# A transposing DMA in place of TensorE transposes for the rounded feed-forward values

## The chip, the cores and the metric

The kernel runs on one core of one Trainium2 chip. The metric is the device time of one execution in microseconds; lower is better. A core has TensorE (PE in the profile), VectorE (DVE), ScalarE (ACT), GpSimd (POOL) and SyncE (SP), which here only issues DMAs. Each engine works through its own instructions in order; they meet through semaphores.

## The reference, cut to what matters

The input x is [16, 128, 256]. A mixing layer (a causal convolution along the last axis of products of the normalised x with a context, contracted with the same context) is added to x, and then a feed-forward layer whose activations are rounded to integers of at most 127 and whose weights are rounded to -1, 0 or 1:

```python
def bit_linear(x, w, b):
    gamma_x = jnp.clip(jnp.max(jnp.abs(x), axis=-1, keepdims=True), 1e-05, None)
    scale_x = 127.0 / gamma_x
    x_dq = jnp.clip(jnp.round(x * scale_x), -128.0, 127.0) / scale_x
    ...
    return jnp.einsum('bsd,hd->bsh', x_ste, w_ste) + b
gate = jax.nn.silu(bit_linear(x, gate_w, gate_b))
val = bit_linear(x, val_w, val_b)
return bit_linear(gate * val, out_w, out_b)
```

`gate * val` has 1024 columns. Its rounded values are called hq here; the last `bit_linear` contracts them over those 1024 columns, so TensorE needs them with the columns on partitions (hqT).

## The kernel before

The 2048 rows of x are cut into 16 tiles of 128 rows x 256 columns. All engines run a software pipeline: `pipeline` calls `step(t)` for t = -3 to 15 and then `drain()`. In step t the engines work on several tiles at once: tile t+3 is centred and normalised (`centre1`, `square1`, `normalise1`), tile t+1 gets its products kv on GpSimd, tile t is convolved in four units on TensorE (`conv`, f32) and multiplied by the context on VectorE (`product`), tile t-1 is mixed, centred and rounded to xq (`mix`, `centre2`, `scale_x`, `quantise_x`), tile t-2 goes through the gate and value matmuls, silu and their product (`gate_val`, `silu`, `hidden`), and tile t-3 is rounded to hq, transposed and projected (`quantise_hidden`, `transpose_hq`, `evacuate_hqT`, `project`). The order on each engine is written out by hand in `step` and `drain`; there is no scheduler.

The part that is changed, for tile t-3 in step t:

- ScalarE (L467, `quantise_hidden`) computes hq = hid * inv_h + ROUND_BITS in f32. The constant is such that the rounded integer sits in the lower two bytes of the f32 in a form that reads as a bfloat16 (`hq16`).
- TensorE (L931, `transpose_chunks`) transposes the eight 128 x 128 blocks of those bfloat16 halves into the PSUM bank o_bank. This stands behind unit 2 of `conv` and ahead of the second half of `gate_val`.
- ScalarE (L473, `evacuate_hqT`) reads the bank as int16, takes the offset off and writes hqT as bfloat16. This stands behind `centre2(t-1)`.
- TensorE (L943, `project`) multiplies hqT by the output weights w_t into o_bank, in eight matmuls, behind unit 3 of `conv`. Behind it on TensorE stand `transpose_xq(t-1)` (L897), unit 0 of the next tile's `conv`, and `gate_val` (L917).
- VectorE (L698, `result`) scales o_bank and adds the residual; SyncE stores it (L283).

Other names used below: L441 is `silu`, L478 and L482 are `centre1`, L502 and L506 are `centre2`, L340 is the reciprocal square root on GpSimd, L644 to L655 are `scale_x` on VectorE (range_x, quant_x), L512 is `quantise_x`, L462 evacuates the transposed v, L434 makes the ternary weights w_t from w_clip. SyncE issues in each step the store of tile t-4 (L283), in even steps three loads of the next two tiles (L266, L270, L271), and the Toeplitz block (L279) once all four units of `conv` are done. The buffers hq, hqT and inv_h are single, hid is double.

Of the kernel before, what the change touches and what calls it, by code (L numbers as in the profile page):

```python
# [29 lines left out]
TILES = D // NH  # L30
P = 128
HALVES = L // P
PAIRS = B * NH * NH
UNIT = 512
HIDDEN = 4 * L
# [14 lines left out]
def build(nc, x_d, c_d, ct_d, toep_d, skip_d, gw_d, vw_d, ow_d, bias_d, ob_d,  # L50
# [4 lines left out]
    with ctx:  # L55
        def sb(name, shape, dt=f32):
            return ctx.enter_context(nc.sbuf_tensor(name, shape, dt))

        def sem(name):
            return ctx.enter_context(nc.semaphore(name))  # L60
# [31 lines left out]
        hq = sb("hq", [P, HIDDEN])  # L92
        hqT = sb("hqT", [P, HIDDEN], bf16)
# [52 lines left out]
        o16 = o_bank[:, :].bitcast(bf16)  # L146
        oi16 = o_bank[:, :].bitcast(i16)
# [73 lines left out]
        inv_h_ready = sem("inv_h_ready")  # L221
        hq_ready = sem("hq_ready")
        hqT_in_psum = sem("hqT_in_psum")
# [8 lines left out]
        def wait(eng, s, n):  # L232

            if n > 0:
                eng.wait_ge(s, n)
# [27 lines left out]
        def _(sp):  # L263
# [37 lines left out]

            def step(t, u, g, active):
                if active(t - 4):
                    store(t - 4, u)
                if u == 0 and active(t) and active(t + 4):
                    load_pair(g + 2)
                if active(t) and active(t + 2):
                    sp.wait_ge(y_ready, 4 * (t + 1))
                    load_toep(t + 2, u)
                if at(t, 0):  # L310

                    sp.wait_ge(rows_zeroed, 1)
                    sp.wait_ge(parts_split, 3)
                    for q in range(3):
                        for p in range(3):
                            r = 32 * q + p
                            sp.dma_start(bias_rows[r:r + 1, :].rearrange("o (a c) -> o a c", c=16),
                                         bias_parts[:, q, :]).then_inc(bias_ready, 16)

            def drain():  # L320
                for t in range(TILES - 4, TILES):
                    store(t, t % 2)
# [94 lines left out]
        def _(act):  # L417
# [46 lines left out]
            def quantise_hidden(t, u, n):  # L464
                act.wait_ge(inv_h_ready, t + 1)
                wait(act, hqT_in_psum, t)
                act.activation(hq[:, 0:n], hid[:, u, 0:n], ACT.Copy, bias=ROUND_BITS,  # L467
                               scale=inv_h[:, :]).then_inc(hq_ready, 1)

            def evacuate_hqT(t, n, bank16=oi16):  # L470
                act.wait_ge(hqT_in_psum, t + 1)
                wait(act, out_in_psum, t)
                act.activation(hqT[:, 0:n], bank16[:, 0:n], ACT.Copy, bias=-float(OFFSET))\  # L473
                   .then_inc(hqT_ready, 1)
# [46 lines left out]
            def step(t, u, g, active):  # L521
# [13 lines left out]
                if active(t - 3):  # L535
                    quantise_hidden(t - 3, 1 - u, HIDDEN)
# [4 lines left out]
                if active(t - 3):  # L541
                    evacuate_hqT(t - 3, HIDDEN)
# [27 lines left out]
            def drain():  # L570
                t, u = TILES - 1, (TILES - 1) % 2
                spread_parts(t - 1, 1 - u)
                evacuate_parts(t - 1, 1 - u)
                silu(t - 1, 1 - u, 0, g_bank)
                centre2(t, u)
                quantise_hidden(t - 2, u, HIDDEN)
# [4 lines left out]
                evacuate_hqT(t - 2, HIDDEN)  # L581
                evacuate_parts(t, u)
                silu(t, u, 0, g_bank)
                silu(t, u, 1, last_g_bank)
                quantise_hidden(t - 1, 1 - u, HIDDEN)
                evacuate_hqT(t - 1, HIDDEN, zi16)
                quantise_hidden(t, u, UNIT)
                evacuate_hqT(t, UNIT, zi16)
# [5 lines left out]
        def _(dve):  # L594
# [202 lines left out]
            def drain():  # L797
# [25 lines left out]
                dve.wait_ge(hqT_in_psum, t)  # L823
# [12 lines left out]
        def _(pe):  # L836
# [98 lines left out]
            def transpose_hq(t, bank16=o16):  # L935
                pe.wait_ge(hq_ready, t + 1)
                if bank16 is o16:
                    wait(pe, res_ready, t)
                transpose_chunks(bank16, range(HCH)).then_inc(hqT_in_psum, 1)

# [7 lines left out]
            def project(t):  # L948
                pe.wait_ge(hqT_ready, t + 1)
                project_chunks(o_bank, range(HCH)).then_inc(out_in_psum, 1)  # L950

            def step(t, u, g, active):
# [34 lines left out]
                if active(t - 3):  # L987
                    transpose_hq(t - 3)
# [12 lines left out]
            def drain():  # L1001
# [8 lines left out]
                transpose_hq(t - 2)  # L1010
# [17 lines left out]
                pe.wait_ge(hqT_ready, t + 1)  # L1028
# [63 lines left out]
```

## Time and profile before

| | us |
|---|---|
| median of 3 runs | 206.98 |
| their lowest and highest | 205.97, 207.36 |
| the profiled execution | 206.17 |
| its span in the trace | 204.6 |
| busy in the span: PE, DVE, POOL, ACT | 177.1, 163.0, 139.5, 134.2 |

The span goes from the first instruction to the last; 1.57 us of the execution lie around it. Busy time counts an engine's instructions; register work, branches, semaphores and the issuing of DMAs are left out. Ends of matmuls are modelled: back-to-back matmuls start closer together than their durations, so the distance between starts is what a matmul takes of TensorE. The trace splits an f32 matmul in two records. In a timeline, "[0.72 <-DVE x L631]" means that the engine sat idle for 0.72 us ahead of the row and that the instruction named ended the wait.

### The profile page before, as it was taken

How to read it: one execution, taken by the hardware profiler on the slowest of the kernel's cores; microseconds unless marked ns; L12 is line 12 of the kernel's file. 1: busy time of each engine (PE TensorE's matmuls, PEld its weight loads, DVE VectorE, ACT ScalarE, POOL GpSimd, SP SyncE). 2: the span in 40 equal slices, each digit the busy share in tenths (PEclk: the TensorE clock that was granted, in tenths of full speed). 3: DMA queues.
4: the chain of work that ended last, by engine and by line, in shares of the span. 5: the costliest groups of instructions: out<-in, count | busy, mean ns of one | idle time of the engine just before them, and what ended most of it. 6: DMA issues, size and time to landing. Idle time of an engine off the chain costs nothing.

```text
span 204.6 us, 3230 instructions
## 1 busy us (share of the span) xinstructions
PE 177.1 (87%) x828; PEld 97.8 (48%) x842; DVE 163.0 (80%) x391; ACT 134.2 (66%) x298; POOL 139.5 (68%) x134
## 2 busy tenths in 40 slices
PE   2980957797969999999999999999999999978753
PEld 2840522343535555555555555555555555545442
DVE  1044999687997888888888888888889898898382
ACT  4544648686967676767676767676766464646651
POOL 1559139997877888888888888888888796132000
PEclk9998599999999999999999999999999999999998
DMA  5999511400006000420042003300000100000001
GB/s 159 282 398 367 167 31 36 148 2 29 0 27 177 28 29 27 119 88 29 26 121 84 26 29 85 123 26 26 29 26 27 29 26 3 26 0 26 3 27 51
DMA packets 10530, 15.13 MB, mean 74 GB/s; under 512 B 2448, under 2 KB 6800, under 8 KB 10128
## 3 DMA queue, kind: packets, MB, share of 16 engines
q1 hardware_dynamic: 10512, 14.93, 23.0%
q8 instruction: 7, 0.11, 0.2%
q14 instruction: 11, 0.09, 0.1%
HBM read 12.79 MB, written 2.10 MB: 73 GB/s over the span
## 4 chain that ended last, share of the span: by engine, by line
POOL 53%; issue 26%; DMA 6%; PE 5%; DVE 4%; SPq 3%; ACT 1%; POOLq 1%; DVEq 0%; ACTq 0%
POOL kv L347 26%; POOL sum L360 9%; POOL rstd L340 7%; DMA w_raw<-in_ow 6%; POOL x_all L373 5%; POOL vc L366 5%; DVE w_sums L705 1%; PE y_a L861 1%; PE y_a L859 1%; DVE hid L674 1%; DVE hmax L680 1%; SPq L294 1%; SPq L279 1%; PE y_c L943 1%; PE o_bank L943 0%
## 5 line engine op out<-in xcount | busy, mean ns | idle before, releaser
L347 POOL TENSOR_TENSOR kv<-vT,ct_all 128x1024 f32<-128x1024 f32 x32 | 62.7, 1959 | 2.9 <-ACT vT L462 1.9
L360 POOL TENSOR_TENSOR sum<-prod 128x512 f32<-128x512 f32 x29 | 37.1, 1279 | 9.8 <-DVE prod L601 9.8
L340 POOL TENSOR_TENSOR rstd<-var,minus_half 128x1 f32<-128x1 f32 x32 | 18.7, 583 | 27.4 <-ACT squares L506 16.5
L441 ACT ACTIVATE silu_g<-g_bank,scales 128x512 f32<-128x512 f32 x31 | 21.2, 683 | 17.6 <-PE v_bank L925 17.6
L861 PE MATMUL y_a<-kv,toep 128*128 128x512 f32 x48 | 25.9, 622 | 1.5 <-DVE prod L601 1.2
L861 PE MATMUL y_b<-kv,toep 128*128 128x512 f32 x48 | 25.8, 620 | 0.5 <-DVE prod L601 0.5
L674 DVE SCALAR_TENSOR_TENSOR hid<-v_bank,scales,silu_g 128x512 f32<-128x512 f32 x31 | 23.1, 744 | 1.7 <-ACT silu_g L441 1.4
L617 DVE TENSOR_REDUCE sum<-sum 128x256 f32<-128x1024 f32 x16 | 19.5, 1220 | 4.9 <-POOL sum L360 4.8
L917 PE MATMUL g_bank<-w_t,xqT 128*128 128x512 bf16 x55 | 16.9, 379 | 3.8 <-DVE hid L674 2.3
L680 DVE TENSOR_REDUCE hmax<-hid 128x1 f32<-128x1024 f32 x16 | 19.4, 1210 | 0.1
L467 ACT ACTIVATE hq<-hid,inv_h 128x1024 f32<-128x1024 f32 (+1 forms) x16 | 17.9, 1119 | 1.4 <-DVE inv_h L692 1.4
L943 PE MATMUL o_bank<-w_t,hqT 128*128 128x256 bf16 x120 | 15.6, 273 | 2.8 <-ACT w_t L434 1.6
L917 PE MATMUL v_bank<-w_t,xqT 128*128 128x512 bf16 x58 | 17.6, 379 | 0.2
L366 POOL TENSOR_TENSOR vc<-v,c_all 128x256 f32<-128x256 f32 x16 | 11.7, 730 | 8.3 <-PE mix_bank L887 8.3
L859 PE MATMUL y_a<-kv,toep 128*128 128x512 f32 x32 | 17.2, 622 | 0.1
L943 PEld LDWEIGHTS o_bank<-w_t,hqT 128*128 128x128 bf16 x120 | 11.6, 98 | 11.9 <-issue 8.2
L861 PE MATMUL y_c<-kv,toep 128*128 128x512 f32 x32 | 16.7, 605 | 0.0
L601 DVE TENSOR_TENSOR prod<-y_b,ct_all 128x512 f32<-128x512 f32 x24 | 16.3, 681 | 0.0
L601 DVE TENSOR_TENSOR prod<-y_a,ct_all 128x512 f32<-128x512 f32 x24 | 16.3, 678 | 0.0
L705 DVE TENSOR_REDUCE w_sums<-w_raw 128x1 f32<-128x2048 f32 x2 | 4.6, 2286 | 14.1 <-DMA w_raw<-in_gw 10.3
L518 ACT ACTIVATE xqT<-z_bank 128x256 bf16<-128x256 int16 x16 | 6.1, 382 | 12.9 <-PE z_bank L897 12.9
L473 ACT ACTIVATE hqT<-o_bank 128x1024 bf16<-128x1024 int16 x14 | 14.1, 1005 | 0.0
(105 smaller groups left out, 375.1 us busy)
## 6 DMA issues: line engine op xcount, KB each, us to landing
x_all<-in_x SPq DMA_DIRECT2D x8, 256.0 KB, 3.6
toep<-in_toep SPq DMA_DIRECT2D x16, 128.0 KB, 2.1
ct_all<-in_ct SPq DMA_DIRECT2D x8, 256.0 KB, 3.7
c_all<-in_c SPq DMA_DIRECT2D x8, 256.0 KB, 4.1
out<-res SPq DMA_DIRECT2D x16, 128.0 KB, 1.8
w_raw<-in_gw SPq DMA_DIRECT2D x1, 1024.0 KB, 8.6
w_raw<-in_vw SPq DMA_DIRECT2D x1, 1024.0 KB, 10.9
w_raw<-in_ow SPq DMA_DIRECT2D x1, 1024.0 KB, 11.3
```

The lines of the kernel that those rows point to most:

```text
L340: pool.tensor_tensor(out, var, minus_half[:, :], ALU.pow).then_inc(done, 1)
L347: pool.tensor_tensor(o.rearrange("p (b i j) -> p b i j", i=NH, j=NH), vT[:, u, half * P:(half + 1) * P].rearrange("p (b i) -> p b i", i=NH ...
L360: pool.tensor_tensor(o, lower, upper, ALU.add).then_inc(sum4_done, 1)
L366: pool.tensor_tensor(vc[:, u, :], v[:, u, :], row(c_all, t), ALU.mult)\
L441: act.activation(silu_g[:, half * UNIT:(half + 1) * UNIT], bank_[:, :], ACT.Silu, scale=scales[:, u, 0:1]).then_inc(silu_done, 1)
L601: dve.tensor_tensor(o.rearrange("p (s j) -> p s j", j=NH), y_bank[Y_OF[u][unit]][:, :].rearrange("p (s j) -> p s j", j=NH), c.unsqueeze(2) ...
L617: dve.tensor_reduce(sum1[:, :], sum4[:, :].rearrange("p (s i) -> p s i", i=NH // 2), AX.X, ALU.add).then_inc(sum1_ready, 1)
L674: dve.scalar_tensor_tensor(hid[:, u, cols], bank_[:, :], scales[:, u, 1:2], silu_g[:, cols], ALU.mult, ALU.mult)\
L680: dve.tensor_reduce(hmax[:, :], hid[:, u, :], AX.X, ALU.max, apply_absolute_value=True).then_inc(hmax_ready, 1)
L861: pe.matmul(bank_[:, :], toep[:, u, 0:P], k[:, half, cols], start=(half == 0), stop=True).then_inc(y_ready, 1)
L917: pe.matmul(bank_[:, :], xqT[:, u, c * P:(c + 1) * P], w_t[:, n, first:first + UNIT], start=(c == 0), stop=False)
L943: mm = pe.matmul(bank_[:, 0:L], hqT[:, c * P:(c + 1) * P], w_t[:, 2, c * L:(c + 1) * L], start=(c == 0), stop=(c == HCH - 1))
```

## The change

ScalarE now rounds in two passes: `quantise_hidden` writes hid * inv_h + ROUND in f32, and a new pass, `integers`, takes ROUND off again and writes the integers as bfloat16 to a new buffer hq_int. It stands right behind `quantise_hidden`. SyncE then transposes hq_int into hqT with one transposing DMA (128 x 1024, bfloat16, 256 KB) and `project` waits for that DMA. The eight transposes on TensorE and the evacuation on ScalarE are gone for all tiles but the last, which keeps the old way (`last_quantise`, `last_evacuate`).

```diff
+            def transpose_hq(t):
+                sp.wait_ge(hq_ready, t + 1)
+                wait(sp, out_in_psum, t)
+                sp.dma_start_transpose(hqT[:, :].rearrange("p (c r) -> p c r", r=P), hq_int[:, :])\
+                  .then_inc(hqT_in, 16)
+
             def step(t, u, g, active):
                 if active(t - 4):
                     store(t - 4, u)
+                if active(t - 3):
+                    transpose_hq(t - 3)
                 if u == 0 and active(t) and active(t + 4):
                     load_pair(g + 2)
...
             def drain():
-                for t in range(TILES - 4, TILES):
+                transpose_hq(TILES - 3)
+                store(TILES - 4, 0)
+                transpose_hq(TILES - 2)
+                for t in range(TILES - 3, TILES):
                     store(t, t % 2)
...
-            def quantise_hidden(t, u, n):
+            def quantise_hidden(t, u):
                 act.wait_ge(inv_h_ready, t + 1)
-                wait(act, hqT_in_psum, t)
-                act.activation(hq[:, 0:n], hid[:, u, 0:n], ACT.Copy, bias=ROUND_BITS,
+                act.activation(hq[:, :], hid[:, u, :], ACT.Copy, bias=ROUND,
+                               scale=inv_h[:, :]).then_inc(hq_rounded, 1)
+
+            def integers(t):
+                act.wait_ge(hq_rounded, t + 1)
+                wait(act, hqT_in, 16 * t)
+                act.activation(hq_int[:, :], hq[:, :], ACT.Copy, bias=-ROUND).then_inc(hq_ready, 1)
...
                 if active(t - 3):
-                    quantise_hidden(t - 3, 1 - u, HIDDEN)
+                    quantise_hidden(t - 3, 1 - u)
+                if active(t - 3):
+                    integers(t - 3)
                 if active(t + 3):
                     centre1(t + 3)
                 if active(t - 1):
                     centre2(t - 1, 1 - u)
-                if active(t - 3):
-                    evacuate_hqT(t - 3, HIDDEN)
...
             def project(t):
-                pe.wait_ge(hqT_ready, t + 1)
+                pe.wait_ge(hqT_in, 16 * (t + 1))
+                wait(pe, res_ready, t)
                 project_chunks(o_bank, range(HCH)).then_inc(out_in_psum, 1)
...
-                if active(t - 3):
-                    transpose_hq(t - 3)
...
                 project(t - 2)
                 keep_busy(6)
-                transpose_hq(t - 1, z16)
-                pe.wait_ge(res_ready, t - 1)
                 project(t - 1)

                 pe.wait_ge(hq_ready, t + 1)
+                pe.wait_ge(aT_ready, t + 1)
                 transpose_chunks(z16, range(0, HCH // 2)).then_inc(hqT_in_psum, 1)
```

In the drain ScalarE has `quantise_hidden` and `integers` of tile 13 ahead of `quantise_x(15)`, and those of tile 14 ahead of the last tile's rounding.

ScalarE's order, one step of the steady part, before (from the evacuation of the transposed v, L462, to the transposed xq, L518):

```order
L462 ACTIVATE vT<-z_bank 128x256
L467 ACTIVATE hq<-hid,inv_h 128x1024
L478 ACTIVATE xs,mean<-x_all 128x256
L482 ACTIVATE xc<-xs,mean 128x256
L502 ACTIVATE x2c<-x,total 128x256
L506 ACTIVATE squares,var<-x2c 128x257
L473 ACTIVATE hqT<-o_bank 128x1024
L441 ACTIVATE silu_g<-g_bank,scales 128x512
L488 ACTIVATE squares,var<-xc 128x257
L512 ACTIVATE xq<-x2c,quant_x 128x256
L518 ACTIVATE xqT<-z_bank 128x256
```

The same place after:

```order
L484 ACTIVATE hq_int<-hq 128x1024
L499 ACTIVATE xs,mean<-x_all 128x256
L503 ACTIVATE xc<-xs,mean 128x256
L523 ACTIVATE x2c<-x,total 128x256
L527 ACTIVATE squares,var<-x2c 128x257
L453 ACTIVATE silu_g<-g_bank,scales 128x512
L509 ACTIVATE squares,var<-xc 128x257
L533 ACTIVATE xq<-x2c,quant_x 128x256
L539 ACTIVATE xqT<-z_bank 128x256
L516 ACTIVATE v<-xc,rstd 128x256
L461 ACTIVATE a_parts<-inv_parts 128x128
```

The evacuation of the transposed hq, which stood behind `centre2` (x2c and its squares), is gone, and a pass of the same width now stands ahead of `centre1` (xs, xc) and `centre2`.

SyncE's order, two steps of the steady part, before (out is the store, toep the Toeplitz block):

```order
L283 DMA out<-res 128x256
L279 DMA toep<-in_toep 128x256
L283 DMA out<-res 128x256
L266 DMA x_all<-in_x 128x512
L270 DMA ct_all<-in_ct 128x512
L271 DMA c_all<-in_c 128x512
L279 DMA toep<-in_toep 128x256
L283 DMA out<-res 128x256
```

The same place after:

```order
L284 DMA out<-res 128x256
L306 DMA_TRANSPOSE hqT<-hq_int 128x8x128
L280 DMA toep<-in_toep 128x256
L284 DMA out<-res 128x256
L306 DMA_TRANSPOSE hqT<-hq_int 128x8x128
L267 DMA x_all<-in_x 128x512
L271 DMA ct_all<-in_ct 128x512
L272 DMA c_all<-in_c 128x512
L280 DMA toep<-in_toep 128x256
L284 DMA out<-res 128x256
```

The transposing DMA stands between the store and the loads of the next two tiles.

TensorE's order at the very end, from the projection of tile 13 (o_bank from w_t and hqT), before:

```order
L943 MATMUL o_bank<-w_t,hqT 128x256 x8
L842 MATMUL y_c<-ones 128x128 x6
L931 MATMUL z_bank<-ident,hq 128x128 x8
L943 MATMUL o_bank<-w_t,hqT 128x256 x8
L931 MATMUL z_bank<-ident,hq 128x128 x4
L931 MATMUL mix_bank<-ident,hq 128x128 x4
L943 MATMUL y_c<-w_t,hqT 128x256 x8
```

The same place after:

```order
L958 MATMUL o_bank<-w_t,hqT 128x256 x8
L863 MATMUL y_c<-ones 128x128 x6
L958 MATMUL o_bank<-w_t,hqT 128x256 x8
L952 MATMUL z_bank<-ident,hq 128x128 x4
L952 MATMUL mix_bank<-ident,hq 128x128 x4
L958 MATMUL y_c<-w_t,hqT 128x256 x8
```

Tile 14 has lost its eight transposes (z_bank from hq); its projection still stands ahead of the transposes of the last tile.

## Rows read from the trace of the kernel before

**Rows 1.** Window 100.0:110.2: length; busy PE, PEld, DVE, ACT, POOL; clock; DMA share; GB/s.

```profile
100.00:110.20 10.20, 10.15 (x51) 5.54 (x50) 9.11 (x24) 7.35 (x18) 8.86 (x8) 1.00 0.37 103
```

**Rows 2.** Timeline of one period: start us, length us, engine, line, what.

```profile
99.20 1.04 PE L943 MATMUL o_bank<-w_t,hqT 128*128 128x256 bf16 x8
...
100.07 0.28 PE L897 MATMUL z_bank<-ident,xq 128*128 128x128 bf16 x2
...
103.56 0.69 ACT L441 ACTIVATE silu_g<-g_bank,scales 128x512 f32<-128x512 f32 x1 [1.07 <-PE v_bank L925]
...
104.41 1.15 ACT L467 ACTIVATE hq<-hid,inv_h 128x1024 f32<-128x1024 f32 x1
...
105.46 0.41 ACT L478 ACTIVATE xs<-x_all 128x256 f32<-128x256 f32 x1
...
105.95 0.61 PE L931 MATMUL o_bank<-ident,hq 128*128 128x128 bf16 x8
...
106.40 0.59 PE L917 MATMUL g_bank<-w_t,xqT 128*128 128x512 bf16 x2
106.41 0.49 ACT L502 ACTIVATE x2c<-x,total 128x256 f32<-128x256 f32 x1
...
108.17 0.21 DVE L644 TENSOR_SCALAR range_x<-xmax,rstd 128x1 f32<-128x1 f32 x1 [0.22 <-POOL rstd L340]
...
108.73 0.20 DVE L655 TENSOR_SCALAR quant_x<-inv_parts,rstd 128x1 f32<-128x1 f32 x1
...
109.22 0.50 ACT L512 ACTIVATE xq<-x2c,quant_x 128x256 f32<-128x256 f32 x1
...
109.41 1.04 PE L943 MATMUL o_bank<-w_t,hqT 128*128 128x256 bf16 x8
```

**Rows 3.** Groups of ScalarE by shape: count, busy us, mean ns.

```profile
L467 ACT ACTIVATE hq<-hid,inv_h 128x1024 f32<-128x1024 f32 x15 | 17.2, 1145 | 0.9 <-DVE inv_h L692 0.9
...
L434 ACT ACTIVATE w_t<-w_clip 128x2048 bf16<-128x2048 f32 x3 | 5.7, 1897 | 0.0
```

**Rows 4.** DMA issues by line: count, KB each, median us from issue to landing.

```profile
x_all<-in_x SPq DMA_DIRECT2D x8, 256.0 KB, 3.6
toep<-in_toep SPq DMA_DIRECT2D x16, 128.0 KB, 2.1
...
c_all<-in_c SPq DMA_DIRECT2D x8, 256.0 KB, 4.1
...
w_raw<-in_ow SPq DMA_DIRECT2D x1, 1024.0 KB, 11.3
...
bias_rows<-bias_parts SPq DMA_DIRECT2D x9, 4.0 KB, 2.0
```

**Rows 5.** Timeline of TensorE, two places in the first steps.

```profile
20.65 0.58 PE L866 MATMUL o_bank<-w_sums,ones 128*128 128x3 f32 x2 [5.83 <-DVE w_sums L705]
...
58.35 1.05 PE L943 MATMUL o_bank<-w_t,hqT 128*128 128x256 bf16 x8 [1.60 <-ACT w_t L434]
```

**Rows 6.** Timeline of TensorE, last projection of the steps, and the end.

```profile
180.44 1.04 PE L943 MATMUL o_bank<-w_t,hqT 128*128 128x256 bf16 x8
...
198.31 1.03 PE L943 MATMUL o_bank<-w_t,hqT 128*128 128x256 bf16 x8 [1.21 <-ACT hqT L473]
199.46 0.40 PE L931 MATMUL z_bank<-ident,hq 128*128 128x128 bf16 x4
```

**Rows 7.** Timeline of ScalarE, step 13 and the drain.

```profile
167.26 0.51 ACT L502 ACTIVATE x2c<-x,total 128x256 f32<-128x256 f32 x1 [0.72 <-DVE x L631]
...
186.93 1.13 ACT L467 ACTIVATE hq<-hid,inv_h 128x1024 f32<-128x1024 f32 x1
188.56 0.51 ACT L512 ACTIVATE xq<-x2c,quant_x 128x256 f32<-128x256 f32 x1 [0.49 <-DVE quant_x L655]
...
195.28 1.15 ACT L467 ACTIVATE hq<-hid,inv_h 128x1024 f32<-128x1024 f32 x1 [0.88 <-DVE inv_h L692]
```

**Rows 8.** Window 20:25, columns as in rows 1.

```profile
20.00:25.00 5.00, 4.35 (x9) 2.29 (x10) 4.76 (x15) 3.00 (x7) 1.08 (x2) 0.50 0.52 174
```

More of the change, by code:

```diff
@@ L92, in build @@
         hq = sb("hq", [P, HIDDEN])
+        hq_int = sb("hq_int", [P, HIDDEN], bf16)
         hqT = sb("hqT", [P, HIDDEN], bf16)
@@ L145, in build @@
         zi16 = z_bank[:, :].bitcast(i16)
-        o16 = o_bank[:, :].bitcast(bf16)
-        oi16 = o_bank[:, :].bitcast(i16)
         parts16 = inv_parts[:, :, :].rearrange("p u s -> p (u s)").bitcast(bf16)
@@ L221, in build @@
         inv_h_ready = sem("inv_h_ready")
+        hq_rounded = sem("hq_rounded")
         hq_ready = sem("hq_ready")
+        hqT_in = sem("hqT_in")
         hqT_in_psum = sem("hqT_in_psum")
@@ L462, in evacuate_vT, with last_quantise, last_evacuate @@
                 act.activation(vT[:, u, :], z_bank[:, 0:L], ACT.Copy).then_inc(vT_ready, 1)
-            def quantise_hidden(t, u, n):
+            def quantise_hidden(t, u):
                 act.wait_ge(inv_h_ready, t + 1)
-                wait(act, hqT_in_psum, t)
-                act.activation(hq[:, 0:n], hid[:, u, 0:n], ACT.Copy, bias=ROUND_BITS,
+                act.activation(hq[:, :], hid[:, u, :], ACT.Copy, bias=ROUND,
[4 more added lines that the diff above has]
+                act.activation(hq_int[:, :], hq[:, :], ACT.Copy, bias=-ROUND).then_inc(hq_ready, 1)
+            def last_quantise(t, u):
+                act.wait_ge(inv_h_ready, t + 1)
+                act.activation(hq[:, 0:UNIT], hid[:, u, 0:UNIT], ACT.Copy, bias=ROUND_BITS,
                                scale=inv_h[:, :]).then_inc(hq_ready, 1)
[L470 to L473, printed above, removed]
+            def last_evacuate(t):
+                act.wait_ge(hqT_in_psum, 1)
+                act.wait_ge(out_in_psum, t)
+                act.activation(hqT[:, 0:UNIT], zi16[:, 0:UNIT], ACT.Copy, bias=-float(OFFSET))\
                    .then_inc(hqT_ready, 1)
@@ L575, in drain @@
                 centre2(t, u)
-                quantise_hidden(t - 2, u, HIDDEN)
+                quantise_hidden(t - 2, u)
+                integers(t - 2)
                 quantise_x(t, u)
@@ L580, in drain @@
                 evacuate_xqT(t, u)
-                evacuate_hqT(t - 2, HIDDEN)
                 evacuate_parts(t, u)
@@ L584, in drain @@
                 silu(t, u, 1, last_g_bank)
[L585 to L588, printed above, removed]
+                quantise_hidden(t - 1, 1 - u)
+                integers(t - 1)
+                last_quantise(t, u)
+                last_evacuate(t)
             pipeline(step, drain)
@@ L822, in drain @@
                 dve.wait_ge(inv_h_ready, t + 1)
-                dve.wait_ge(hqT_in_psum, t)
+                dve.wait_ge(hq_ready, t)
                 dve.tensor_scalar(hq[:, UNIT:], hid[:, u, UNIT:], inv_h[:, :], ROUND_BITS,
@@ L933, in transpose_chunks @@
                 return mm
[L935 to L939, printed above, removed]
             def project_chunks(bank_, chunks):
@@ L1009, in drain @@
                 gate_val_bias(t - 1, 1 - u, 1)
-                transpose_hq(t - 2)
                 transpose_xq(t, u, TILES)
@@ L1027, in drain @@
                 transpose_chunks(last_hqT16, range(HCH // 2, HCH)).then_inc(last_hqT_in_psum, 1)
-                pe.wait_ge(hqT_ready, t + 1)
+                pe.wait_ge(hqT_ready, 1)
                 project_chunks(last_out_bank, range(0, HCH // 2))
```

## The prediction

> **What bounds the kernel now.** I read the busy time by stretch first. In one period of the steady part TensorE is busy for 10.15 of 10.20 us, ScalarE for 7.35, VectorE for 9.11, GpSimd for 8.86 [rows 1]. So TensorE sets the period, although the chain that ended last runs mostly over GpSimd's lines, which are nearly as full. The timeline of that period [rows 2] gives the order of events: the projection of one tile starts at 99.20 and that of the next at 109.41, a period of 10.21 us. The reader is to see two things there. TensorE starts the eight transposes of hq at 105.95 and the gate matmuls behind them at 106.40, so they take 0.45 us of the period. And ScalarE's pass over hq stands at 104.41, directly ahead of the centring (xs at 105.46, x2c at 106.41), from which a chain leads on: squares, reciprocal root on GpSimd, range_x on VectorE at 108.17, quant_x at 108.73, xq on ScalarE at 109.22, its transposes on TensorE (at 100.07 for the tile before), and from there to the gate matmuls and the next silu. Last I read the DMA issues [rows 4] and the drain [rows 6, 7].
>
> **What is removed.** TensorE loses 0.45 us in each of 13 steps: at most 12 x 0.45 = 5.4 us over the 12 intervals between the projections of the steps (58.35 to 180.44, that is 122.09 us [rows 5, 6]). ScalarE loses the evacuation behind the squares. It had not been late: what follows it, xq, also needs quant_x (108.73 + 0.20 = 108.93), 0.3 us ahead of its start at 109.22.
>
> **What is added on ScalarE.** The second pass is 1024 wide, SBUF to SBUF, f32 to bf16. The same operation on 2048 columns took 1.90 us and the first pass on 1024 took 1.15 [rows 3]; half of 1.90 is 0.95, so it lies between 0.95 and 1.15, and I take 1.05. It waits for the first pass to end, so it can't overlap its tail: the next instruction starts at 1.15 + 0.05 + 0.95 = 2.15 us behind the start of hq instead of 1.05 (104.41 to 105.46), 1.10 us later. That is no cheap place, since the chain above hangs on it. From silu to silu the loop is: silu to hq 0.85 (103.56 to 104.41), the two passes 2.15, xs to x2c 0.95, x2c to range_x 1.76, from there to the end of quant_x 0.76, hand-over and xq 0.55, hand-over to TensorE with its weight load 0.15, and from the transposes of xq to silu 3.49 (100.07 to 103.56). The sum is 10.66 us. It is over the 10.21 of today, so the 0.45 that TensorE gains is lost, and another 0.45 per interval with it, even if the DMA costs nothing. In steps 13 to 15 xs is gone, and x2c waited 0.72 us for VectorE in step 13 [rows 7]; there the 1.10 is mostly covered, and the gain and the loss about cancel.
>
> **What is added by the DMA.** From the issue on SyncE to the landing there is now a time L, and `project` waits for it. Everything on TensorE behind `project` waits too: the transposes of xq, the next unit of `conv`, the gate matmuls. Through these a second loop closes: project to silu 4.36 (99.20 to 103.56), silu to hq 0.85, first pass 1.15, hand-over 0.05, second pass 1.05, hand-over to SyncE 0.05, L, weight load and start of the projection 0.15. That is 7.66 + L per tile. It overtakes the ScalarE loop from L = 3.0 us on (10.66 - 7.66). SyncE is free when the integers are ready: the store ahead of the DMA waits for a result that VectorE writes ahead of inv_h, and the three loads stand behind it. They may be pushed back by microseconds without harm, as their data are used a step later; the same goes for the Toeplitz block.
>
> The trace shows no transposing DMA, so L is bounded by the nearest rows [rows 4]. From below: a plain DMA of 128 KB lands after 2.1 us, and the tiny SBUF to SBUF ones after 2.0, so L is not under 2.1. From above: the slowest of the 1 MB loads took 11.3. Three loads of the same 256 KB are issued back to back: the first (x_all) lands after 3.6 us, the last (c_all) after 4.1. I take the slower, L = 4.1: the rows of the same size are the nearest, and no row gives a reason why a transposing write should be quicker than a plain one.
>
> The Trainium skill (Advanced Engine Details and Errata, section X-Bar Transpose (TRN2)) says that transposing DMAs are as fast as regular ones. By that rule L would be that of a plain 256 KB transfer, under the 4.1 us of [rows 4], and the second loop might not bind. No run so far shows it.
>
> **The sum.** In the steps: 12 x (7.66 + 4.1) = 141.1 us, less 0.5 for the two steps without the evacuation of v, against 122.09: +18.5. In the drain: the second pass of tile 13 (hq at 186.93) stands ahead of xq of the last tile: 186.93 + 2.15 = 189.08 instead of 188.56, +0.5, and the rest follows [rows 7]. Then hq of tile 14 starts at 195.28 + 0.5, its integers are ready 2.3 us later at 198.1, the DMA lands at 202.2, and the projection starts at 202.3 and not at 198.31. TensorE's order puts the last tile's transposes behind it, at 203.2 instead of 199.46 [rows 6]: +3.75 in all (with L: L - 0.35). What comes behind them is unchanged. Against the profiled execution's 206.17 us that gives 206.17 + 18.5 + 3.75 = 228.4, or 175.2 + 13 x L in general for L over 3. The profiled execution lies 0.8 us under the median of the runs, within their spread, so I don't shift it: 228.
>
> **Rivals.** (1) The DMA is hidden and the ScalarE loop binds. For it: 2.1 us for 128 KB leaves room under 3.0. Against it: 256 KB took 3.6 to 4.1, though in company. With L = 2.1: 9 intervals with 0.45 more are +4.1, the last three nothing, the drain +1.7: 212.
>
> (2) The eight 128 x 128 blocks pass through the transposing path one behind the other, at more than 1 us each. The price by rows is the upper bound, L = 11.3: 175.2 + 146.9 = 322. TensorE would then idle for over 8 us per tile, and after an idle time of 5.83 us [rows 5] the granted clock was 0.50, that is 1.2 GHz in place of 2.4 [rows 8], which adds to it. For it: nothing in the trace has transposed by DMA, and small pieces are dear: 4 KB took as long as 128. Against it: 16 DMA engines can share blocks. The Trainium skill (VectorE: DVE Perf Modes, section The three transpose paths) gives 1309 ns for a 128 x 128 bf16 block by DMA and 390 ns by TensorE; eight of the first would be 10.5 us, an estimate from that page, and 312 us by the sum above. Its price for TensorE isn't borne out: the eight here took 0.45 us together.
>
> (3) Faster. TensorE's 0.45 us per step is what sets the period, and it comes off whole: 206.17 - 5.4 + 1.7 for the drain = 202.5. The place is the transposes behind `conv` unit 2. It decides if the second pass delays xs by under some 0.2 us instead of 1.10 (so that the ScalarE loop stays under 9.76) and L is under 2.1. Against it: the pass can't be much shorter than its rows, and ScalarE runs without a gap from silu to xq.
>
> **How the numbers follow.** Forecast, the DMA loop with L from 3 to about 8.5: 0.54. Hidden DMA, 212: 0.21. Serial blocks, at or over 290: 0.15. Faster: 0.05. Something near no change, if the ScalarE loop is shorter than I read it and the DMA is quick: 0.05. About 1% is what a measurement of this kernel can tell from no change. So faster 0.05, same 0.05, slower 0.90. The range goes from 208, under the hidden case, to 290, which is L = 8.8; what is left out is most of rival 2 and the fast case, some 0.2.
>
> **What would show it.** The second pass: about 1.05 us, starting 1.2 us behind hq. L: issue to landing of the transposing DMA, 4.1. TensorE's longest wait should be of the projection for that DMA, 1.9 us per tile (11.76 less 10.15 - 0.45 of work), and the period 11.76. If the projection doesn't wait and the period is 10.7, rival 1 holds and the step on L was wrong. If L is over 8 with a clock under 1.00, rival 2. If the period is under 10.2, the ScalarE loop was misread. In the drain the last transposes should stand 0.9 us behind the start of the projection of tile 14.

## The result and the profile after

The changed kernel takes 218.46 us (median of 4 runs, 216.99 to 220.89) where the kernel before takes 207.17 beside it: a ratio of 1.053, 95% interval 1.044 to 1.063. In some executions of one and the same kernel the clock is lower for longer and the time some per cent more (220.89 here; one of the one-pass version below took 243.43 at a clock of 0.748), and the ratios leave these out. The profiled execution took 217.40 us, its span is 215.5 us against 204.6, so 10.9 us have to be found.

The stretch of one period, in the columns of [rows 1], and then two stretches of the drain:

```profile
101.50:112.20 10.70, 10.07 (x40) 4.92 (x42) 9.10 (x25) 7.60 (x18) 8.82 (x9) 1.00 0.27 66
203.00:207.70 4.70, 0.00 (x0) 0.00 (x0) 3.09 (x6) 2.27 (x3) 0.00 (x0) 0.91 0.38 85
207.70:213.20 5.50, 4.63 (x24) 3.00 (x24) 1.39 (x3) 0.60 (x1) 0.00 (x0) 0.50 0.08 27
```

TensorE is now busy for 10.07 of 10.70 us, where it was busy for 10.15 of 10.20. In the last stretch the granted clock is 0.50, that is 1.2 GHz, behind a stretch in which TensorE did nothing at all.

The timeline of the same period, ScalarE (beside [rows 2]; L478 is the first pass, L484 the second):

```profile
105.89 0.69 ACT L453 ACTIVATE silu_g<-g_bank,scales 128x512 f32<-128x512 f32 x1 [1.07 <-PE v_bank L946]
...
106.74 1.15 ACT L478 ACTIVATE hq<-hid,inv_h 128x1024 f32<-128x1024 f32 x1
107.92 1.06 ACT L484 ACTIVATE hq_int<-hq 128x1024 bf16<-128x1024 f32 x1
108.88 0.40 ACT L499 ACTIVATE xs<-x_all 128x256 f32<-128x256 f32 x1
...
109.82 0.49 ACT L523 ACTIVATE x2c<-x,total 128x256 f32<-128x256 f32 x1
...
112.38 0.51 ACT L533 ACTIVATE xq<-x2c,quant_x 128x256 f32<-128x256 f32 x1 [0.56 <-DVE quant_x L676]
...
116.58 0.69 ACT L453 ACTIVATE silu_g<-g_bank,scales 128x512 f32<-128x512 f32 x1 [1.07 <-PE v_bank L946]
```

The second pass is 1.06 us long and starts 1.18 us behind the first. xs starts 2.14 us behind the start of hq (106.74 to 108.88) where it was 1.05. From silu to silu it is 10.69 us.

TensorE in that period (L958 is the projection, L918 the transposes of xq, L938 the gate matmuls):

```profile
101.51 1.05 PE L958 MATMUL o_bank<-w_t,hqT 128*128 128x256 bf16 x8 [0.51 <-DMA hqT<-hq_int]
102.40 0.28 PE L918 MATMUL z_bank<-ident,xq 128*128 128x128 bf16 x2
...
108.47 0.59 PE L938 MATMUL g_bank<-w_t,xqT 128*128 128x512 bf16 x2
...
112.20 1.05 PE L958 MATMUL o_bank<-w_t,hqT 128*128 128x256 bf16 x8 [0.56 <-DMA hqT<-hq_int]
113.08 0.27 PE L918 MATMUL z_bank<-ident,xq 128*128 128x128 bf16 x2
```

quant_x on VectorE:

```profile
112.15 0.20 DVE L676 TENSOR_SCALAR quant_x<-inv_parts,rstd 128x1 f32<-128x1 f32 x1
```

Two things arrive at almost the same moment. The DMA holds the projection until 112.20, so that TensorE comes to the transposes of xq at 113.08. And xq itself, which waits for quant_x (112.35) and ends at 112.89, is ready for them, with the weight load, at about 113.04.

SyncE's issues; L306 is the transposing DMA, L267 the load of x:

```profile
76.36 2.40 SPq L306 DMA_TRANSPOSE hqT<-hq_int  x1
...
109.00 1.24 SPq L306 DMA_TRANSPOSE hqT<-hq_int  x1
110.28 0.58 SPq L267 DMA_DIRECT2D x_all<-in_x  x1
```

The issue alone holds SyncE for 1.24 us, against 0.58 for the load behind it. Time from issue to landing, in the columns of [rows 4]:

```profile
x_all<-in_x SPq DMA_DIRECT2D x8, 256.0 KB, 3.2
```

```profile
hqT<-hq_int SPq DMA_TRANSPOSE x15, 3.1
```

L is 3.1 us, not 4.1. The projections of two tiles wait longer for the DMA. Here the first one of the kernel and the first such tile:

```profile
58.21 1.05 PE L958 MATMUL o_bank<-w_t,hqT 128*128 128x256 bf16 x8 [2.19 <-ACT w_t L446]
...
80.25 1.05 PE L958 MATMUL o_bank<-w_t,hqT 128*128 128x256 bf16 x8 [1.27 <-DMA hqT<-hq_int]
```

The tile at 80.25 is the one whose DMA was issued at 76.36 and held SyncE for 2.40 us; its period was 11.37. The other has its projection at 166.44, 11.68 us behind the one before; its issue took 2.00 us. Their DMAs landed 3.8 and 4.1 us after the issue began.

The end, TensorE, beside [rows 6] (L952 are the last tile's transposes):

```profile
187.13 1.05 PE L958 MATMUL o_bank<-w_t,hqT 128*128 128x256 bf16 x8 [0.59 <-DMA hqT<-hq_int]
...
200.44 1.04 PE L958 MATMUL o_bank<-w_t,hqT 128*128 128x256 bf16 x8
...
207.77 1.89 PE L958 MATMUL o_bank<-w_t,hqT 128*128 128x256 bf16 x8 [4.96 <-DMA hqT<-hq_int]
209.45 0.63 PE L952 MATMUL z_bank<-ident,hq 128*128 128x128 bf16 x4
```

**Where the 10.9 us come from.** The first projection stands at 58.21 (58.35 before). The nine intervals to that of step 12 take 96.55 us (10.73 each, most of them 10.64) against 91.9: +4.7. The last three take 32.4 us against 30.2: +2.2. From the last projection of the steps to the end it is 215.5 - 187.13 = 28.4 us against 24.2: +4.2. Of these, 2.8 lie ahead of the projection of tile 14 (20.64 from 187.13 to 207.77, against 17.87; 0.4 of it ahead of tile 13's projection, the rest between the two), and 1.4 behind it (7.73 against 6.29), where the eight matmuls take 1.89 us and not 1.03.

### The profile page after: what moved, and what is told of

It reads as the page before. It is cut to its first block, busy times and chain, and to the rows that moved or that the text cites. A ratio compares the mean times of both kernels' runs of the same rounds, so it can differ in the third digit from the quotient of the medians.

```text
span 215.5 us, 3008 instructions
## 1 busy us (share of the span) xinstructions
PE 177.4 (82%) x711; PEld 90.9 (42%) x722; DVE 162.6 (75%) x391; ACT 137.0 (64%) x298; POOL 138.2 (64%) x134
## 4 chain that ended last, share of the span: by engine, by line
POOL 44%; issue 31%; DMA 8%; DVE 4%; SPq 4%; PE 4%; ACT 3%; POOLq 0%; DVEq 0%; ACTq 0%
POOL kv L359 23%; DMA c_all<-in_c 7%; POOL rstd L352 7%; POOL vc L378 5%; POOL x_all L385 5%; POOL sum L372 5%; DMA hqT<-hq_int 1%; PE o_bank L958 1%; ACT hq L478 1%; PE y_c L958 1%; SPq L280 1%; SPq L271 1%; DVE sum L638 1%; DVE prod L622 1%; SPq L267 1%
## 5 line engine op out<-in xcount | busy, mean ns | idle before, releaser
L958 PE MATMUL o_bank<-w_t,hqT 128*128 128x256 bf16 x120 | 16.5, 283 | 15.7 <-DMA hqT<-hq_int 13.5
L882 PE MATMUL y_a<-kv,toep 128*128 128x512 f32 x48 | 26.3, 629 | 0.2 <-POOL kv L359 0.2
L958 PEld LDWEIGHTS o_bank<-w_t,hqT 128*128 128x128 bf16 x120 | 10.9, 101 | 28.2 <-DMA hqT<-hq_int 23.6
L938 PE MATMUL g_bank<-w_t,xqT 128*128 128x512 bf16 x51 | 16.0, 378 | 4.6 <-DVE hid L695 2.4
L938 PE MATMUL v_bank<-w_t,xqT 128*128 128x512 bf16 x62 | 18.4, 378 | 0.0
L880 PE MATMUL y_a<-kv,toep 128*128 128x512 f32 x32 | 18.1, 650 | 0.0
L478 ACT ACTIVATE hq<-hid,inv_h 128x1024 f32<-128x1024 f32 x15 | 17.2, 1146 | 0.9 <-DVE inv_h L713 0.9
L484 ACT ACTIVATE hq_int<-hq 128x1024 bf16<-128x1024 f32 x15 | 15.9, 1057 | 0.5
L658 DVE TENSOR_REDUCE xmax<-x2c 128x1 f32<-128x256 f32 x16 | 6.7, 418 | 10.8 <-ACT x2c L523 10.8
L726 DVE TENSOR_REDUCE w_sums<-w_raw 128x1 f32<-128x2048 f32 x2 | 4.6, 2286 | 13.5 <-DMA w_raw<-in_gw 9.8
## 6 DMA issues: line engine op xcount, KB each, us to landing
w_raw<-in_ow SPq DMA_DIRECT2D x1, 1024.0 KB, 10.5
```

The costliest lines, as they stand in the source:

```text
L882: pe.matmul(bank_[:, :], toep[:, u, 0:P], k[:, half, cols], start=(half == 0), stop=True).then_inc(y_ready, 1)
L938: pe.matmul(bank_[:, :], xqT[:, u, c * P:(c + 1) * P], w_t[:, n, first:first + UNIT], start=(c == 0), stop=False)
L958: mm = pe.matmul(bank_[:, 0:L], hqT[:, c * P:(c + 1) * P], w_t[:, 2, c * L:(c + 1) * L], start=(c == 0), stop=(c == HCH - 1))
```

## The experiments

All medians are of timed runs, each with runs of the kernel before on the same chip (206.4 to 206.6 us). The question was which of two loops sets the new period: the DMA loop (7.66 + L, 10.76 us with the measured L) or the ScalarE loop (10.66 us by the prediction), since the trace shows both within 0.1 us of each other.

**A plain DMA of the same size** (the transposition is left out).

```diff
-                sp.dma_start_transpose(hqT[:, :].rearrange("p (c r) -> p c r", r=P), hq_int[:, :])\
+                sp.dma_start(hqT[:, :], hq_int[:, :])\
```

> The changed kernel with a plain copy of the same 256 KB in place of the transposing DMA (leaves the transposition of hq out). Measured in the changed kernel: the transposing DMA lands after 3.1 us, its issue holds SyncE for 1.24 us, and the period is 10.64 us. Theory 1, the DMA loop (7.66 + L per tile) binds: with a plain L of 2.1 to 2.5 the period falls, but no further than the ScalarE loop's 10.66 as I read it, so it can only show if that reading is too long; L itself is what is wanted here. Theory 2, the ScalarE loop binds: the period stays at 10.6 to 10.7 and TensorE's wait ahead of the projection goes. In the drain the projection of tile 14 starts 0.6 to 1 us earlier under both. Total 216 to 218 by theory 2; 210 to 213 if the DMA loop alone had set the period.

Measured: 214.82 us, ratio 1.036 (1.028 to 1.045). The DMA's landing, and two projections in a row:

```profile
hqT<-hq_int SPq DMA_DIRECT2D x15, 256.0 KB, 2.3
```

```profile
123.44 1.04 PE L958 MATMUL o_bank<-w_t,hqT 128*128 128x256 bf16 x8
...
134.00 1.04 PE L958 MATMUL o_bank<-w_t,hqT 128*128 128x256 bf16 x8
```

L is 2.3 us, TensorE no longer waits for the DMA in the steady part, and still the period is 10.56. So the DMA doesn't set it; that it is the loop through ScalarE's second pass is shown by the runs with one pass and with the pass alone, below. A transposing DMA of 256 KB lands 0.8 us later than a plain one, and its issue is 0.77 us longer (1.24 against 0.47). The last two intervals of the steps are 9.6 and 9.8 us, where the changed kernel has 10.35, and from tile 13's projection to that of tile 14 it is 6.59 us in place of 7.33. The total lies between the two expected ranges.

**Half of the DMA** (512 of 1024 columns are transposed, the rest of hqT is zero).

```diff
-                sp.dma_start_transpose(hqT[:, :].rearrange("p (c r) -> p c r", r=P), hq_int[:, :])\
+                sp.dma_start_transpose(hqT[:, 0:UNIT].rearrange("p (c r) -> p c r", r=P),
+                                       hq_int[:, 0:UNIT])\
```

> The transposing DMA moves only the first 512 of the 1024 columns; the other half of hqT is zero (leaves half of the transposition out). ScalarE's two passes keep their width. If the time to landing is a fixed part plus a part per block, L falls from 3.1 to some 2.5; if it is all fixed it stays. The issue on SyncE falls from 1.24 to about 0.6 us if it is paid per block. Theory 1 (DMA loop): the period falls by the same amount as L. Theory 2 (ScalarE loop): the period stays at 10.6 to 10.7.

Measured: 216.81 us, ratio 1.050 (1.046 to 1.054). Landing, and an issue on SyncE:

```profile
hqT<-hq_int SPq DMA_TRANSPOSE x15, 2.5
```

```profile
120.12 1.20 SPq L306 DMA_TRANSPOSE hqT<-hq_int  x1
```

Two projections:

```profile
112.09 1.04 PE L960 MATMUL o_bank<-w_t,hqT 128*128 128x256 bf16 x8
...
122.66 1.05 PE L960 MATMUL o_bank<-w_t,hqT 128*128 128x256 bf16 x8
```

L falls to 2.5 as expected, and the period is 10.57, as with the plain DMA. The total is 2 us above that run all the same; in its profile the excess lies behind the steps, where the clock is 0.81 between 193 and 201 us. The issue does not halve: 1.20 us against 1.24. The guess that it is paid per block was wrong. What it pays for, the runs do not show; the plain DMA was issued in 0.47.

**A second DMA ahead of the first.** It writes a spare buffer; SyncE and the second pass also wait for the spare DMA of the tile before (not shown here).

```diff
+                sp.dma_start_transpose(w_abs[:, 0:HIDDEN].rearrange("p (c r) -> p c r", r=P),
+                                       hq_int[:, :]).then_inc(spare_in, 16)
                 sp.dma_start_transpose(hqT[:, :].rearrange("p (c r) -> p c r", r=P), hq_int[:, :])\
                   .then_inc(hqT_in, 16)
```

> A second transposing DMA of the same data to a spare buffer is issued ahead of the real one, so that the real one lands later, by about its issue time of 1.24 us (L = 4.3 from the first issue). Theory 1, the loop 7.66 + L binds from L = 3.0 on: period 12.0, total 218.5 + 13 x 1.24 = 234.6. Theory 2, the ScalarE loop alone binds and the DMA has slack: under 222.

Measured: 254.16 us, ratio 1.234 (1.226 to 1.242), 20 us over what the DMA loop gives. SyncE, then two projections:

```profile
121.07 1.24 SPq L310 DMA_TRANSPOSE w_abs<-hq_int  x1
122.35 1.32 SPq L312 DMA_TRANSPOSE hqT<-hq_int  x1
```

```profile
113.58 1.05 PE L965 MATMUL o_bank<-w_t,hqT 128*128 128x256 bf16 x8 [2.09 <-DMA hqT<-hq_int]
...
125.60 1.05 PE L965 MATMUL o_bank<-w_t,hqT 128*128 128x256 bf16 x8 [2.04 <-DMA hqT<-hq_int]
```

The real DMA is issued 1.28 us later and lands 3.2 us after that, so L from the first issue is 4.5, and 7.66 + L is 12.2. The period is 12.02: as in the changed kernel (10.76 against 10.64) the formula is 0.1 to 0.2 too long, and the period goes with L. That is not all, though. Nine of the twelve periods are 13.5 to 14.7 us long. The windows of one of them and of the period of 12.02:

```profile
99.89:106.70 6.81, 6.81 (x28) 3.98 (x29) 3.87 (x7) 2.06 (x6) 3.87 (x3) 0.75 0.41 125
106.70:113.58 6.88, 4.79 (x15) 1.71 (x13) 5.33 (x17) 5.54 (x13) 4.93 (x5) 1.00 0.46 95
113.58:125.60 12.02, 9.93 (x40) 4.95 (x42) 9.06 (x24) 7.60 (x18) 8.81 (x8) 1.00 0.31 69
```

In the long period the clock is 0.75 in its first half, so that a part of it runs at 1.2 GHz; in the short one it is 1.00 throughout. TensorE had waited 2.0 to 3.0 us for the DMA ahead of each. So the longer loop, which costs 1.4 us per tile by itself, comes with 1.7 us more in many tiles through the clock. In the changed kernel, with waits of 0.5 us and two of 1.27 and 1.57, the clock is 1.00 in the periods behind them. Why it falls behind some of the long waits and not behind others, the runs do not show.

**One pass on ScalarE** (leaves the rounding to integers out for all tiles but the last).

```diff
-                act.activation(hq[:, :], hid[:, u, :], ACT.Copy, bias=ROUND,
-                               scale=inv_h[:, :]).then_inc(hq_rounded, 1)
+                wait(act, hqT_in, 16 * t)
+                act.activation(hq_int[:, :], hid[:, u, :], ACT.Copy,
+                               scale=inv_h[:, :]).then_inc(hq_ready, 1)
```

> One ScalarE pass writes the scaled values to hq_int in bfloat16, the second pass is gone (leaves the rounding to integers out for all tiles but the last). Both loops fall by 1.10 us: ScalarE loop 9.56, DMA loop 9.66, and TensorE's own work is 9.76. Theory: the period is 9.8 us and the total 218.5 - 12 x 0.85 - 1.1 = 207, so that the TensorE time saved shows for the first time, and the drain's wait eats it. Rival: VectorE or GpSimd have a loop of their own near 10.2, then the period stays at 10.2 and the total at 212.

Measured: 206.28 us, ratio 0.996 (0.992 to 1.000). Projections:

```profile
77.76 1.05 PE L957 MATMUL o_bank<-w_t,hqT 128*128 128x256 bf16 x8 [0.99 <-DMA hqT<-hq_int]
...
87.57 1.04 PE L957 MATMUL o_bank<-w_t,hqT 128*128 128x256 bf16 x8
...
97.38 1.04 PE L957 MATMUL o_bank<-w_t,hqT 128*128 128x256 bf16 x8
```

Behind the late DMA at 77.76 the period is 9.81 and TensorE doesn't wait: this is its own work, 10.21 less the 0.45 of the transposes. No other engine has a loop at 10.2. The gain of 0.4 us per interval appears as soon as the second pass is gone, and the drain and the late DMAs take it back. The plain DMA with two passes gave 10.56: that the second pass costs 0.75 us per interval there is what these two runs show together.

**The kernel before with the second pass alone.** It writes a buffer that nobody reads; TensorE's transposes stay.

```diff
+                if active(t - 3):
+                    act.wait_ge(hq_ready, t - 2)
+                    act.activation(hq_int[:, :], hq[:, :], ACT.Copy, bias=-ROUND)\
+                       .then_inc(spare_done, 1)
                 if active(t + 3):
                     centre1(t + 3)
```

> The kernel before, with its TensorE transposes, plus an extra ScalarE pass of 1024 columns (hq to a bfloat16 buffer that nobody reads) where the changed kernel has its second pass. No DMA is added. Theory 2 (ScalarE loop): the pass lengthens the loop above TensorE's 10.21: with the evacuation of hqT still in place xq starts 2.81 us behind x2c, so 10.66 + 0.25 = 10.9 per interval in steps 3 to 12, total 207 + 9 x 0.7 = 213. Rival (ScalarE has slack, since it is busy for 7.35 of 10.20 us): no change, 207.

Measured: 214.44 us, ratio 1.040 (1.033 to 1.047). Projections:

```profile
126.24 1.05 PE L949 MATMUL o_bank<-w_t,hqT 128*128 128x256 bf16 x8
...
137.05 1.05 PE L949 MATMUL o_bank<-w_t,hqT 128*128 128x256 bf16 x8
```

10.81 us per tile, 0.60 more than before. The pass is 1.06 us long: the loop through ScalarE had some slack, and the rest shows. On an engine that is busy for 7.35 of 10.20 us it costs 7.9 us in all, without any DMA. The projection of tile 14 in the drain of this execution:

```profile
207.47 1.87 PE L949 MATMUL o_bank<-w_t,hqT 128*128 128x256 bf16 x8 [1.21 <-ACT hqT L475]
```

The matmuls run at half speed here too, although no DMA was waited for.

**The second pass behind centre2.**

```diff
-                if active(t - 3):
-                    integers(t - 3)
                 if active(t + 3):
                     centre1(t + 3)
                 if active(t - 1):
                     centre2(t - 1, 1 - u)
+                if active(t - 3):
+                    integers(t - 3)
```

> The changed kernel with the second pass behind centre2 (where the evacuation stood) instead of ahead of centre1. The ScalarE loop loses 1.1 us, but the DMA is issued some 1.9 us later. Theory 1 (DMA loop): 7.66 + 3.1 + 1.9 = 12.6 per interval up to step 12, total near 236. Theory 2 (ScalarE loop alone): the period falls to about 10.2, total 212.

Measured: 253.90 us, ratio 1.228 (1.219 to 1.236). Two projections of the profiled execution, an interval in which the clock was 1.00:

```profile
101.73 1.05 PE L958 MATMUL o_bank<-w_t,hqT 128*128 128x256 bf16 x8 [2.42 <-DMA hqT<-hq_int]
...
114.13 1.14 PE L958 MATMUL o_bank<-w_t,hqT 128*128 128x256 bf16 x8 [2.42 <-DMA hqT<-hq_int]
```

12.40 us at full clock, the only interval of the twelve under 13.5, against the expected 12.6. The next interval is 14.06 with a clock of 0.88 over it, and such intervals make the step from 236 to 254. At this place the pass is out of the one loop and lengthens the other.

**Tile 14 by TensorE.** The drain's only exposed DMA goes; tile 14 is rounded, transposed and evacuated as before. ScalarE's part of the edit; TensorE gets the eight transposes back, and SyncE's last transposing DMA goes:

```diff
-                quantise_hidden(t - 1, 1 - u)
-                integers(t - 1)
+                quantise_bits(t - 1, 1 - u)
+                evacuate14(t - 1)
                 last_quantise(t, u)
                 last_evacuate(t)
```

> The changed kernel, but tile 14, whose transposition stands alone in the drain, goes through TensorE and ScalarE as before. Theory: the drain's loss is that of this one tile, 2.8 us of waiting for the DMA and 1.4 us for matmuls at half clock behind the idle time: 218.5 - 4.2 = 214.3, with the last eight matmuls at 272 ns instead of 418. Rival: the drain's loss comes from the order of the last tiles, then 217 or more.

Measured: 214.72 us, ratio 1.040 (1.034 to 1.046); 3.7 us under the changed kernel by the medians, and 2.8 by the ratios (1.040 against 1.053). From the last projection of the steps on:

```profile
187.19 1.05 PE L969 MATMUL o_bank<-w_t,hqT 128*128 128x256 bf16 x8 [0.62 <-DMA hqT<-hq_int]
...
207.00 1.05 PE L969 MATMUL o_bank<-w_t,hqT 128*128 128x256 bf16 x8 [1.12 <-ACT hqT L493]
...
209.30 1.05 PE L969 MATMUL y_c<-w_t,hqT 128*128 128x256 bf16 x8 [0.47 <-ACT hqT L505]
```

The eight matmuls of tile 14 take 1.05 us again, the wait ahead of them is 1.12, and from them to the end of the span (213.2) it is 6.2 us, against 6.29 before and 7.73 in the changed kernel. Both parts of the loss around tile 14 are gone. The profiled span is only 2.3 us shorter, because the clock fell elsewhere in this execution: between 197 and 202 us it is 0.66, and the last tile's gate matmuls take twice their time. So a part of what was won is lost to the clock at another place; the two one-pass runs with the same drain below show it whole, 24.4 us behind the last projection of the steps against 24.2 before.

**Rounding in one pass, nothing left out.** hid * inv_h + 1536 is written as float16, which rounds it to an integer. The DMA transposes that. One more matmul per tile takes 1536 times the column sums of the weights off; the sums are made once, with eight matmuls and a copy. Tile 14 by TensorE.

```diff
-                act.activation(hq[:, :], hid[:, u, :], ACT.Copy, bias=ROUND,
-                               scale=inv_h[:, :]).then_inc(hq_rounded, 1)
+                wait(act, hqT_in, 16 * t)
+                act.activation(hq_int[:, :], hid[:, u, :], ACT.Copy, bias=ROUND16,
+                               scale=inv_h[:, :]).then_inc(hq_ready, 1)
...
+                pe.matmul(o_bank[:, 0:L], minus4[:, :], offset_rows, start=True, stop=False)
+                project_chunks(o_bank, range(HCH), True).then_inc(out_in_psum, 1)
```

> Tile 14 by TensorE as above, and one ScalarE pass that rounds by itself: hid * inv_h + 1536 written as float16, whose spacing there is 1; the DMA transposes that, and one more matmul per tile (256 columns, 0.11 us) takes the offset 1536 x column sum of the weights off in PSUM. Nothing is left out. Both loops fall by 1.1 us (9.56 and 9.66), TensorE's work is 9.87 per tile; once, eight matmuls and a copy for the column sums cost some 1.5 us. Theory: 12 intervals at 9.9 = 119 instead of 122, so 206.2 - 3.3 + 1.5 = 204.5, a little under the kernel before. Rival: another loop (VectorE, GpSimd) stays at 10.2: 207.5.

Measured: 207.18 us, ratio 1.001 (0.997 to 1.006). No gain. The time is near that of the rival, but its mechanism isn't there: the steady period is 9.91, as the theory has it.

**One pass and tile 14 by TensorE** (leaves the rounding out for tiles 0 to 13), to see whether the gain is there at all.

> Both repairs without the float16 offset: one ScalarE pass per tile (leaves the rounding to integers out for tiles 0 to 13) and tile 14 by TensorE. Theory: the period is the 9.80 us that the one-pass run showed, 0.41 under the kernel before, and the drain is that of the kernel before, 24.2 us. 12 x 0.41 = 4.9, less 1 to 2.5 for tiles whose DMA lands a microsecond late: 203 to 204. Rival, that the saving of the one-pass run was something else than period plus drain: 206 again. If it is 203, the float16 version's 207 lost its gain to its own extra matmul (0.11 per tile) and to late DMAs.

Measured: 203.79 us, ratio 0.987 (0.983 to 0.991). It is there, at 1.3%.

**The last two once more, on one chip.**

> The float16 version once more, on the same chip as the one-pass version below. By the traces of the two (periods 9.91 and 9.80, drains of 24.3 and 24.4 us) it should be 1.3 us slower than that one, 205.1 where that one gives 203.8, though its first timing was 207.2. If the first timing holds, more than 3 us lie between them and the traces leave 2 of them unexplained.

> The one-pass version with tile 14 by TensorE once more (leaves the rounding to integers out for tiles 0 to 13), beside the float16 version: 203.8 again.

Measured: the float16 version 206.62 us, ratio 1.001 (0.999 to 1.004); the one without rounding 203.91, ratio 0.990 (0.986 to 0.993). The float16 version's TensorE around its first projection (L1036 makes the sums, L989 takes the offset off):

```profile
57.33 1.05 PE L1036 MATMUL o_bank<-w_t,minus 128*128 128x256 f16 x8 [1.26 <-ACT w_t L453]
58.85 0.28 PE L989 MATMUL o_bank<-w_abs,minus 128*128 128x256 f16 x1 [0.48 <-ACT w_abs L600]
58.97 1.04 PE L981 MATMUL o_bank<-w_t,hqT 128*128 128x256 f16 x8
...
68.78 0.27 PE L989 MATMUL o_bank<-w_abs,minus 128*128 128x256 f16 x1
```

The one-pass version's period:

```profile
117.13 1.04 PE L968 MATMUL o_bank<-w_t,hqT 128*128 128x256 bf16 x8
...
126.93 1.04 PE L968 MATMUL o_bank<-w_t,hqT 128*128 128x256 bf16 x8
```

The spans of the profiled executions are 204.3 and 201.2 us. Of the 3.1 between them 1.5 lie between 57.33 and 58.85 (sums, the wait for the copy), paid once, and 14 x 0.11 = 1.5 in the extra matmul (9.91 against 9.80 per tile in the steady part). In the first pair of profiles this didn't show. The float16 version's profiled execution was its fastest, 204.41 us where the median was 207.18: its first projection stands at 58.22 and not at 58.97, and one of its DMAs landed late where the second execution has two. The medians were right. The 12 intervals take 121.0 us (58.97 to 179.95), and not the 119 of the theory, as two of them, 11.1 and 11.2 us, have a late DMA. So the correct way to round in one pass spends 3.0 us on the sums and the extra matmuls and 2.5 on late DMAs, about what the shorter period brings, and no version here that leaves nothing out beats the kernel before.

## Why the prediction came out as it did

**The direction, the range and the two loops.** Slower was forecast with 0.90, and the time lies in the range of 208 to 290. The second pass behaved as worked out: 1.06 us (1.05 forecast), xs 1.09 us later (1.10). The ScalarE loop was put at 10.66 and is 10.56 to 10.57 where it binds alone. The DMA loop, 7.66 + L, is 0.1 to 0.2 too long: 10.76 where 10.64 was measured, 12.2 for the doubled DMA where it was 12.02.

**The step that missed is the size of L.** The point of 228 rests on L = 4.1, taken from a plain load of 256 KB that stood behind two others. L is 3.1 for the transposing DMA; the plain DMA of the same size, from SBUF to SBUF and alone when it is issued, lands after 2.3. With 3.1 the prediction's own sum, 175.2 + 13 x L, is 215.5 against the profiled 217.4. That they are so close is in part luck: the intervals come out 1.5 us too long in it, and against that it lacks the late DMAs (1.8) and the clock in the drain (1.4). The loads of [rows 4] differ from the copy in two things: they stand three in a row, and they read the kernel's inputs in device memory and not SBUF. The first is the likelier reason for their 3.6 to 4.1 us, but no run separates the two. The transposition adds 0.8 us, nearly all of it as a longer issue. Another slip changes nothing of the total: the expected wait of the projection, 11.76 less 9.70, is 2.1 us and not 1.9; measured were 0.5 to 0.7.

**By that the verdict between forecast and rival 1 falls differently.** The forecast said that the DMA loop binds by far, at 11.76 us per tile. It binds by less than 0.1: 10.64 with the transposing DMA, 10.56 without any wait for it. Of the 0.43 us that a steady interval is over the 10.21 of before, 0.35 are there with the DMA that nothing waits for; the kernel before with the second pass alone already takes 214.4. Rival 1, 212, named the loop that makes most of the loss in steps 3 to 12, and was too low for the steps at the end, for the late tiles and for the drain.

**The steps at the end.** In the last two steps the interval is 10.35 instead of the 9.99 of before. ScalarE has no xs there, and it is the DMA loop that binds: the projection waits 0.59 us. With the plain DMA these intervals are 9.6 and 9.8. The prediction's formula gives 10.5 at L = 3.1 (10.76 less 0.25); rival 1 had nothing.

**The drain.** +2.8 us ahead of the projection of tile 14 was measured, and L - 0.35 = 2.75 was the term. Not forecast: 1.4 us more. TensorE stood still for 4.96 us ahead of that projection and ran its last 24 matmuls at a granted clock of 0.50. The prediction used the clock only for the rival with a large L. [Rows 8] had shown the same fall behind an idle time of 5.83 us, and the drain's wait is of that kind. The link is close but not tight. In all six profiled executions in which tile 14 went by DMA its eight matmuls take 1.7 to 1.9 us, and in six of the seven in which it went by TensorE 1.0; the seventh is the kernel before with the second pass, 1.87 us behind a wait of 1.21. So the long wait isn't the only thing that brings the clock down there.

**The two rules on transposing DMAs.** The Trainium skill's rule that transposing DMAs are as fast as regular ones (Advanced Engine Details and Errata, X-Bar Transpose (TRN2)) was weighed against L = 4.1. The measured pair is 3.1 against 2.3 us at 256 KB, so at this size it doesn't hold, but it pointed to the better side of the point taken. The loads beside which the prediction put it were slower than either. The 1309 ns for a 128 x 128 block (VectorE: DVE Perf Modes, The three transpose paths) in the Trainium skill isn't a price per block in one DMA: eight blocks land after 3.1 us, four after 2.5, which is 0.15 us per further block. Rival 2, serial blocks at over 1 us each, falls with that.

**Rival 3, faster.** Its place was right: without the second pass the period is 9.80, as 10.21 less 0.45 and a little. Its conditions were not met by the change. For the period only the one on the second pass was needed: at L = 3.1 the DMA loop without that pass lies at 9.66 by the formula, and TensorE's own work at 9.80 binds. The rival's total of 202.5 needed the other as well: with one pass and L = 3.1 in the drain it was 206.28.

**Not foreseen at all: late DMAs.** In two tiles of the profiled execution the issue took 2.0 and 2.4 us, and these projections came 1.0 and 0.7 us late. Together they are 1.8 us of the loss. They don't fall at random: it is tile 2 and tile 10, and the same two tiles are late with the plain DMA, with half of the DMA, with the doubled one, with tile 14 by TensorE and with one pass; only with the pass behind `centre2` (tile 6) and in the float16 version (tile 7, once tile 10 too) it is others. The cause stays open.

## What to carry to other kernels

A pass ahead of a chain lengthens the loop through that chain by its full length, however idle its engine is on average, and what the loop had as slack is all that is spared (1.06 us of pass, 0.60 to 0.75 us per iteration here); close the loop from the engine's instruction back to itself and add it up before counting what another engine saves. Price a DMA by a row of one that stood alone and went between the same memories, or give it a range, and compare its landing with the slack in the loop that waits for it. When a bound engine is relieved by moving work to a DMA, look at the last iterations by themselves: there nothing is behind the wait to cover it, and TensorE's clock can fall with it.

## What the runs showed of the hardware

A transposing DMA of 128 x 1024 bfloat16, SBUF to SBUF, lands 3.1 us after its issue; a plain one of the same bytes after 2.3; 128 x 512 transposed after 2.5. The issue holds SyncE for 1.24 us (1.20 for half the size), against 0.47 for the plain copy, so a second one behind it is issued 1.28 us later and landed 3.2 us after its own issue.

In one or two tiles of each profiled execution the DMA of hqT lands 0.6 to 1.8 us late. In four kernels an issue on SyncE is then longer (2.0 to 2.4 us in place of 1.2 to 1.3). With one pass the issue takes its usual 1.24 us and the landing is 4.4 to 4.9 in place of 3.1; with the plain DMA it is 0.47, and 3.4 and 3.5 in place of 2.3. Executions of one kernel agree on the tile: 2 and 10 in both profiles of the one-pass version with tile 14 by TensorE, 7 in both of the float16 version, of which one has tile 10 as well. The kernel before has a long issue too, where it meets a load that has time to spare:

```profile
124.18 1.72 SPq L266 DMA_DIRECT2D x_all<-in_x  x1
```

There it cost nothing; with a DMA in the loop the interval is 0.6 to 1.6 us longer each time. What causes it was not tried.

With the doubled DMA TensorE waited for 2.0 to 3.0 us in each tile, and its clock fell to 1.2 GHz in some tiles and not in others; in the steps of the changed kernel it didn't fall behind waits of 0.5 us, nor behind two of 1.27 and 1.57. At the end of a kernel it was at 0.50 behind 4.96 us without work.
